# Transitions placed anew, routing weights in three buffers, and a memory attention with two buffers of turned tokens

**Profiler page.** How to read it: one execution, slowest core, us unless ns; L and a number is a source line. 1 busy time by engine, 2 the same in 40 slices (tenths; PEclk the granted TensorE clock), 3 DMA queues, 4 the chain that set the end, 5 groups by cost and what they waited for, 6 DMA issues and landing times.

```text
span 1149.8 us, 18125 instructions
## 1 busy us (share of the span) xinstructions
PE 1009.6 (88%) x6456; PEld 766.3 (67%) x6456; DVE 734.1 (64%) x1639; ACT 573.9 (50%) x1129; POOL 401.7 (35%) x519
## 2 busy tenths in 40 slices
PE   4799868999877997789999866799999979999998
PEld 3566537878766876665664655566655568888887
DVE  6477757557767555688887755876676254545554
ACT  3688754445334543136667432265566535544443
POOL 5524413344204434523223024324210133444443
PEclk9899989899999998779999988899999989999999
DMA  6946624474320467754521345834521153555553
GB/s 180 244 94 149 137 62 148 128 195 134 115 99 7 135 160 178 135 87 122 131 48 40 106 111 97 149 92 76 129 44 32 17 159 115 153 158 162 159 156 108
DMA packets 82067, 136.54 MB, mean 119 GB/s; under 512 B 11565, under 2 KB 40518, under 8 KB 79546
## 3 DMA queue, kind: packets, MB, share of 16 engines
q1 hardware_dynamic: 71034, 101.93, 30.0%
q0 software_dynamic: 10944, 33.45, 17.1%
HBM read 113.41 MB, written 22.97 MB: 119 GB/s over the span
## 4 chain that ended last, share of the span: by engine, by line
PE 56%; DVE 17%; DMA 9%; ACT 6%; POOL 5%; issue 5%; SPq 1%; DVEq 0%; ACTq 0%; POOLq 0%
PE psum L615 34%; PE psum L908 7%; DMA ff_w<-weights_out 6%; PE psum L875 6%; PE psum L884 5%; ACT probs L1057 2%; DVE nmx L1373 1%; DVE nmx L1370 1%; DVE psum L1975 1%; POOL keys L1120 1%; PE psum L834 1%; DVE ff_s L1970 1%; DVE nmx L1371 1%; DMA weights_out<-combine 1%; DVE probs L1464 1%
## 5 line engine op out<-in xcount | busy, mean ns | idle before, releaser
L615 PE MATMUL psum<-ff_xh,ff_wh 128*128 128x512 f32 x424 | 176.3, 416 | 25.8 <-POOL ff_wl L1931 16.9
L1059 ACT ACTIVATE probs<-psum 128x512 f32<-128x512 f32 x256 | 144.1, 597 | 76.6 <-PE psum L875 73.0
L875 PE MATMUL psum<-queries,keys 128*128 128x512 f32 x384 | 154.9, 434 | 11.4 <-ACT probs L1057 5.9
L615 PE MATMUL psum<-ff_xh,ff_wl 128*128 128x512 f32 x392 | 156.4, 399 | 0.0
L1970 DVE TENSOR_TENSOR ff_s<-psum,ff_w 128x512 f32<-128x512 f32 x98 | 67.6, 689 | 126.3 <-DMA ff_w<-weights_out 116.5
L1931 POOL TENSOR_TENSOR ff_wl<-ff_raw,ff_wh 128x512 fp32r<-128x512 f32 x92 | 119.0, 1295 | 70.8 <-ACT ff_wh L1883 70.1
L1872 ACT ACTIVATE ff_hh<-psum 128x512 fp32r<-128x512 f32 x114 | 67.9, 596 | 143.0 <-DVE psum L1975 142.2
L615 PE MATMUL psum<-ff_wh,ff_hh 128*128 128x256 f32 x456 | 131.4, 292 | 4.8 <-DVE ff_hl L1985 4.6
L884 PE MATMUL psum<-keys,queries 128*128 128x512 f32 x256 | 117.1, 474 | 17.4 <-DVE nmx L1371 8.8
L615 PE MATMUL psum<-ff_wh,ff_hl 128*128 128x256 f32 x456 | 130.6, 290 | 0.0
L1936 POOL TENSOR_TENSOR ff_wl<-ff_raw,ff_wh 128x256 fp32r<-128x256 f32 x92 | 68.7, 746 | 172.1 <-ACT ff_wh L1890 172.1
(11 more groups left out here) (263 smaller groups left out, 2173.0 us busy)
## 6 DMA issues: line engine op xcount, KB each, us to landing
ff_w<-weights_out SPq DMA_DIRECT2D x94, 256.0 KB
ff_raw<-in_ff SPq DMA_DIRECT2D x92, 256.0 KB, 4.1
ff_raw<-in_ff SPq DMA_DIRECT2D x106, 128.0 KB, 2.2
keys_out<-keys_turned SPq DMA_DIRECT2D x24, 512.0 KB, 3.7
keys<-keys_out POOLq DMA_DIRECT2D x48, 256.0 KB, 5.0
queries_out<-queries_turned SPq DMA_DIRECT2D x24, 256.0 KB, 3.5
keys<-keys_out POOLq DMA_DIRECT2D x48, 128.0 KB, 5.4
queries<-queries_out POOLq DMA_DIRECT2D x32, 192.0 KB, 4.0
```

The lines of the kernel that those rows point to most:

```text
L615: last = eng.matmul(dst, lhs[i](k), rhs[j](k), start=start and n == 0, stop=stop and n == groups * len(pairs) - 1, skip_group_check=True)
L875: then(eng.matmul(dst, kst[buf(c)][:, pair, kt * P:(kt + 1) * P], qst[buf(c)][:, :, pair, :], start=True, stop=True, skip_group_check=True ...
L1059: ins = eng.activation(dst, src, ACT.Exp, scale=SCALE)
```

**Timings so far.**

- Runs: 1157.52 us median (1154.7 to 1158.51, 3 runs)
- Profiled execution: 1151.56 us, its span 1149.8 us
- TensorE matmul (PE): 1009.6 us busy, 88% of the span
- VectorE (DVE): 734.1 us, 64%
- ScalarE (ACT): 573.9 us, 50%
- GpSimd (POOL): 401.7 us, 35%
- DMA: 136.54 MB, mean 119 GB/s
- Chain that ended last, by engine: PE 56%, DVE 17%, DMA 9% (`ff_w<-weights_out` alone 6%), ACT 6%, POOL 5%, issue 5%

**Computes.**

```python
def _L1_xattn_ref(hidden_states, memory_tokens, memory_mask):        # memory attention
    scores = jnp.einsum('bsd,bmd->bsm', hidden_states, memory_tokens) * scale      # scale = 1/16
    scores = jnp.where(memory_mask[:, None, :], scores, neg_inf)
    attn = jax.nn.softmax(scores, axis=-1)
    readout = jnp.einsum('bsm,bmd->bsd', attn, memory_tokens)
    return jnp.where(valid_b[:, None, None], readout, jnp.zeros_like(readout))

def _L1_ffn_ref(x, router_w, shared_gate, shared_up, shared_down, w_gate, w_up, w_down):
    shared = jax.nn.silu(xf @ shared_gate) * (xf @ shared_up) @ shared_down
    probs = jax.nn.softmax(xf @ router_w, axis=-1)
    topk_vals, topk_ids = jax.lax.top_k(probs, TOP_K)
    combine = zeros.at[arange(N)[:, None], topk_ids].add(topk_vals)
    gated = jax.nn.silu(jnp.einsum('nd,edf->enf', xf, w_gate))
    up = jnp.einsum('nd,edf->enf', xf, w_up)
    routed = jnp.einsum('ne,end->nd', combine, jnp.einsum('enf,efd->end', gated * up, w_down))
    return shared + routed

for l in range(4):
    x = x + tanh(g_xattn[l]) * _Ll_xattn_ref(_layernorm(x), ctx, ...)
    x = x + tanh(g_ffn[l]) * _Ll_ffn_ref(_layernorm(x), ...)
```

**Patch.** The feed-forwards keep three raw blocks instead of four, and three buffers of routing weights instead of two; the weights of tile n+1 are now asked for where those of tile n were, and ahead of the load of block n+3. The memory attention gets a second pair of buffers for turned tokens, so that batch 1 is normalized and turned during the first feed-forward and each later batch one round-pair ahead; the scale 1/16 is put on the turned tokens instead of on each maximum; the low halves of the contexts of batches 2 and 3 are made on GpSimd. GpSimd's clearing of the query stack of attention 2 becomes a hook in feed-forward 1. Several hooks, leads and sends move by one to three tiles, and FOLLOW puts routing earlier in attentions 0 and 3.

```diff
--- before.py
+++ after.py
@@ -70,7 +70,9 @@
 
 SU, SS, SD, SW = 0, D, D + 1, 2 * D + 1
 
-RAWS = 4
+RAWS = 3
+
+WEIGHTS = 3
 
 
 WQ, WK, WV, WO, WKI, WVI = range(6)
@@ -105,25 +107,26 @@
 
 
 HOOKS = [{0: [("late", "ot"), ("late", "oe")], 1: [("late", "wo")], 3: [("late", "wd"), ("late", "wr")],
-         4: [("late", "wn")], 5: [("statistics", 1), ("normal", 1)],
-         6: [("turn", 1), ("halves", 1)], 8: [("logits", 1), ("route", 1, 0), ("route", 1, 1)],
+         4: [("late", "wn")], 5: [("statistics", 1)], 6: [("normal", 1)],
+         7: [("turn", 1), ("halves", 1)], 9: [("logits", 1), ("route", 1, 0), ("route", 1, 1)],
          10: [("route", 1, 2)], 11: [("weights", 1)], 12: [("combine", 1)], 15: [("add", 0)],
          16: [("mem", "scale"), ("extra", 0), ("extra", 1)], 17: [("mem", "round")],
          18: [("mem", "diag"), ("mem", "whole")], 19: [("mem", "spread")], 20: [("mem", "normal")],
-         21: [("mem", "turn")], 22: [("mem", "context0")], 23: [("mem", "context1")],
-         24: [("mem", "mask")], 25: [("mem", "kept")]},
+         21: [("mem", "turn")], 22: [("mem", "context0"), ("mem", "spread1")],
+         23: [("mem", "context1"), ("mem", "normal1")], 24: [("mem", "mask"), ("mem", "turn1")],
+         25: [("mem", "kept")]},
          {-1: [("logits", 0), ("route", 0, 0), ("route", 0, 1), ("route", 0, 2)],
-         0: [("weights", 0), ("combine", 0), ("statistics", 1)], 1: [("normal", 1)],
+         0: [("weights", 0), ("combine", 0), ("extra", 0), ("statistics", 1)], 1: [("normal", 1)],
          2: [("turn", 1), ("halves", 1)], 3: [("logits", 1)], 4: [("route", 1, 0)],
          5: [("route", 1, 1)], 6: [("route", 1, 2)], 7: [("weights", 1)], 9: [("combine", 1)],
          11: [("add", 0)]},
          {0: [("late", "ot")], 1: [("late", "oe")], 2: [("late", "wo"), ("late", "wd")],
-         3: [("late", "wn")], 4: [("statistics", 1)], 5: [("normal", 1), ("extra", 0)],
-         6: [("turn", 1), ("halves", 1)], 9: [("add", 0)]},
+         3: [("late", "wn")], 4: [("statistics", 1)], 5: [("normal", 1)],
+         6: [("turn", 1), ("halves", 1)], 9: [("add", 0), ("extra", 0)]},
          {0: [("late", "ot"), ("late", "oe")], 1: [("late", "wo")], 2: [("late", "wd")],
-         3: [("statistics", 1), ("normal", 1)], 4: [("turn", 1)], 5: [("halves", 1)],
-         6: [("logits", 1)], 7: [("route", 1, 0)], 8: [("route", 1, 1)], 9: [("route", 1, 2)],
-         10: [("weights", 1)], 12: [("combine", 1)], 26: [("add", 0)]}]
+         3: [("statistics", 1)], 4: [("normal", 1)], 5: [("turn", 1)], 6: [("halves", 1)],
+         7: [("logits", 1)], 8: [("route", 1, 0)], 9: [("route", 1, 1)], 10: [("route", 1, 2)],
+         11: [("weights", 1)], 13: [("combine", 1)], 26: [("add", 0)]}]
 
 LEADS = {2: {9: [("au", 0), ("kt", 0, 0), ("kt", 0, 1), ("ke", 0, 0), ("ke", 0, 1), ("kw", 0)],
          12: [("ln", 0)], 13: [("lm", 0)], 14: [("kr", 0, 0), ("xt", 0), ("xe", 0)],
@@ -131,15 +134,15 @@
          16: [("tq", 0), ("qe", 0), ("qw", 0), ("ln", 1)],
          17: [("kt", 1, 0), ("ke", 1, 0), ("lm", 1)],
          18: [("kt", 1, 1), ("ke", 1, 1), ("xt", 1), ("xe", 1)]},
-         3: {7: [("au", 0), ("kp", 0, 0), ("sq", 0, 0), ("ms", 0, 0)],
-         8: [("kk", 0, 0), ("tk", 0, 0), ("te", 0, 0)],
-         10: [("kp", 0, 1), ("sq", 0, 1), ("ln", 0), ("ms", 0, 1), ("kk", 0, 1)],
-         11: [("tk", 0, 1), ("te", 0, 1), ("kw", 0), ("lm", 0)], 12: [("xt", 0), ("xe", 0)],
-         13: [("q", 0)], 14: [("sq", 0, 2), ("ms", 0, 2), ("kk", 0, 2), ("tq", 0), ("qe", 0)]}}
-
-SENDS = {2: [("kw", 14), ("qw", 18)], 3: [("kw", 15), ("qw", 15)]}
-
-MEMORY_HOOKS = {5: [("clear",), ("statistics", 0)], 7: [("normal", 0)], 8: [("turn", 0), ("halves", 0)]}
+         3: {7: [("kp", 0, 0), ("sq", 0, 0), ("ms", 0, 0)],
+         8: [("au", 0), ("kk", 0, 0), ("tk", 0, 0), ("te", 0, 0)],
+         10: [("kp", 0, 1), ("sq", 0, 1), ("ln", 0), ("ms", 0, 1), ("kk", 0, 1), ("lm", 0)],
+         11: [("xt", 0), ("xe", 0), ("tk", 0, 1), ("te", 0, 1), ("kw", 0)],
+         12: [("q", 0), ("sq", 0, 2), ("ms", 0, 2), ("kk", 0, 2)], 13: [("tq", 0), ("qe", 0)]}}
+
+SENDS = {2: [("kw", 14), ("qw", 18)], 3: [("kw", 13), ("qw", 13)]}
+
+MEMORY_HOOKS = {5: [("clear",)], 6: [("statistics", 0)], 7: [("normal", 0)], 8: [("turn", 0), ("halves", 0)]}
 
 
 UNITS_OF_BATCH = 2 * NH
@@ -191,7 +194,7 @@
 SUM_AFTER = {0: 5.6, 2: 7.8, 3: 4.6}
 
 
-FOLLOW = {0: (17.6, 4.6, 20), 2: (30.2, 9.2, 0), 3: (25.6, 9.2, 25.6)}
+FOLLOW = {0: (17.6, 4.6, 13), 2: (30.2, 9.2, 0), 3: (25.6, 9.2, 16)}
 
 
 
@@ -449,6 +452,7 @@
     ff_raw = at("ff_raw", PREG, [P, RAWS, BW])
     ff_wh = at("ff_wh", PREG + RAWS * BW * 4, [P, 2, BW], F32R)
     ff_wl = at("ff_wl", PREG + (RAWS + 2) * BW * 4, [P, 2, 3 * D], F32R)
+    ff_w2 = at("ff_w2", PREG + (RAWS + 4) * BW * 4, [P, HALF])
     pn = at("pn", KREG + 24576, [P, 2, M])
     pt_lo = at("pt_lo", KREG + 8192, [P, 2, KT, P], F32R)
     bias_raw = at("bias_raw", PREG + 16384, [P, NB, D])
@@ -488,7 +492,7 @@
             "xn": at(f"ff_xn{i}", SREG, [P, 4, D]),
             "xh": [at(f"ff_xh{i}{h}", k + 4096 * (h + 1), [P, KC, HALF], F32R) for h in range(2)],
             "xl": [at(f"ff_xl{i}", k + 12288, [P, KC, HALF], F32R), xl_second],
-            "s": at(f"ff_s{i}", q, [P, 2, HALF]), "w": at(f"ff_w{i}", q + 4096, [P, 2, HALF]),
+            "s": at(f"ff_s{i}", q, [P, 2, HALF]), "w": [at(f"ff_w{i}{n}", q + 4096 + 2048 * n, [P, HALF]) for n in range(2)] + [ff_w2],
             "hh": at(f"ff_hh{i}", q + 8192, [P, 2, HALF], F32R),
             "hl": at(f"ff_hl{i}", q + 12288, [P, 2, HALF], F32R),
             "first": [at(f"ff_first{i}{n}", q + 8192 + 4096 * n, [P, BW]) for n in range(2)]})
@@ -501,6 +505,8 @@
     xt_lo = sb("xt_lo", [P, KC, S], F32R)
     o_n = sb("o_n", [P, QT, D])
     ot_hi, ot_lo = xt_hi, xt_lo
+    mt_hi = [xt_hi, at("mt_hi", SREG + 8192, [P, KC, S], F32R)]
+    mt_lo = [xt_lo, at("mt_lo", SREG + 10240, [P, KC, S], F32R)]
     o_tmp = sb("o_tmp", [P, D])
     consts = sb("consts", [P, 8])
     is_img, not_img = (consts[:, 4 * i:4 * i + 4] for i in range(2))
@@ -1965,9 +1971,10 @@
 
             def weighted(n, slot):
 
-                eng.wait_ge(sems[f"d_fw{slot}"], (n // 2 + (ff_before(f, f"d_fw{slot}") + 1)) * 16)
+                s = n % WEIGHTS
+                eng.wait_ge(sems[f"d_fw{s}"], (n // WEIGHTS + (ff_before(f, f"d_fw{s}") + 1)) * 16)
                 w(eng, "f_sd", n + 1)
-                then(eng.tensor_tensor(ff_s[:, slot, :], psum[:, GATE_BANKS[slot], :], ff_w[:, slot, :], ALU.mult), "f_sw")
+                then(eng.tensor_tensor(ff_s[:, slot, :], psum[:, GATE_BANKS[slot], :], ff_w[s][:, :], ALU.mult), "f_sw")
 
             def gated(n, slot):
                 w(eng, "f_sw", n + 1)
@@ -2072,15 +2079,15 @@
         ones = 2 if SHARED_FIRST.get(f) else 0
 
         def load_weights(eng, n):
-            slot, h = n % 2, half_of(n)
-            w(eng, "f_sw", n - 1)
+            slot, h = n % WEIGHTS, half_of(n)
+            w(eng, "f_sw", n - WEIGHTS + 1)
             if n % tiles < ones:
-                eng.dma_start(ff_w[:, slot, :], a["one"].to_broadcast([P, HALF])).then_inc(sems[f"d_fw{slot}"], 16)
+                eng.dma_start(ff_w[slot][:, :], a["one"].to_broadcast([P, HALF])).then_inc(sems[f"d_fw{slot}"], 16)
                 return
             if n % tiles == ones:
                 eng.wait_ge(sems["d_wm"], weights_written(f, h))
             src = wm[f][h][bass.ds(n % tiles, 1), :, :].rearrange("one g (r c) -> (one g) r c", r=1)
-            eng.dma_start(ff_w[:, slot, :], src.to_broadcast([RUNS, RUN, HALF])).then_inc(sems[f"d_fw{slot}"], 16)
+            eng.dma_start(ff_w[slot][:, :], src.to_broadcast([RUNS, RUN, HALF])).then_inc(sems[f"d_fw{slot}"], 16)
 
         def sp_weights(eng):
             if f != 1:
@@ -2094,12 +2101,15 @@
 
         def sp(eng, first, last):
             for n in range(first, last + 1):
+                if not sign:
+                    if n == 2:
+                        load_weights(eng, n)
+                    if n + 1 == tiles:
+                        weights_out(eng, 1)
+                    if n + 1 < N:
+                        load_weights(eng, n + 1)
                 if 2 + RAWS <= n + 3 < N:
                     load_tile(eng, n + 3)
-                if not sign:
-                    load_weights(eng, n)
-                    if n == tiles - 1:
-                        weights_out(eng, 1)
 
         return pe, act, pool, dve, sp, sp_first, sp_weights
 
@@ -2109,6 +2119,8 @@
     def memory_pe(eng):
         def turn_x(b):
             wait(eng, "c_xn", b + 1)
+            if b == 1:
+                wait(eng, "q_sc", 1)
             wait(eng, "c_lo", b)
             for c in range(KC):
                 for qt in range(QT):
@@ -2121,8 +2133,8 @@
             wait(eng, "c_lo", b + 1)
             wait(eng, "c_pn", i - 1)
             dst = psum[:, 4 + i % 2, :]
-            passes(eng, dst, [lambda c: xt_hi[:, c, qt * P:(qt + 1) * P],
```

(70 more changed lines are left out.)

**Effect.** The edit saved 3.3% of the run time.

The changed kernel took 1119.63 us (median of 4 runs, 1114.69 to 1121.13) where the kernel before, run beside it, took 1156.86 us: a ratio of 0.967, 95% interval 0.964 to 0.971. On three of the five chips of the experiments it was run again, at 1121.0, 1123.26 and 1121.69 us against 1153.87, 1152.63 and 1153.65 us of before (0.971, 0.973 and 0.972). The gain is thus 37 us in the first measurement and 29 to 33 us in the later ones; the forecast was 24.5 us and a range that ended at 1119 us.

The account below looks back on a forecast made before the run. The prediction took TensorE to bound the kernel over most of its span, the change acting where TensorE runs short of work. It summed 8 + 4 + 8 + 6 - 1 = 25 us, from 1157.5 to say 1133 us, range 1119 to 1149.

Parts of the forecast that it names:

- single microseconds either way: 0: Placements other than the earlier routing for the last feed-forward: each moves single microseconds either way, priced at 0.
- Weights asked for ahead: Three buffers request routing weights a tile sooner, ahead of the block load: 8 us in the second feed-forward, 4 in the first.
- The memory attention: TensorE idles 12 of 51 us; turning ahead, fewer VectorE steps and context halves on GpSimd were to win 8 us.
- fit: About 3 us of VectorE's work moves into the first feed-forward, where VectorE is busy 91 of 141 us, and should fit.
- Transitions: Last feed-forward: earlier routing takes the weights' store (5.50 us) and part of the block load (4.37 us) off the chain: 6 us.
- Three raw blocks: The third raw buffer instead of a fourth shortens the lead of block loads: 1 us charged.
- The forecast's case for a slower kernel: Three raw buffers starve ScalarE's splits in the last feed-forward: 1 us on each of 50 tiles, some 1182 us; slower 0.05.

**Why the direction was right and the size was not.**

The forecast was 1133 us, a gain of 24.5; the kernel gained 37.2 us in the first measurement and 29.4 to 32.9 us in three later ones, where it took 1121.0 to 1123.3 us. Its time of 1119.6 us in the first measurement is at the very edge of the range of 1119 to 1149 us (the ratio times the time of before gives 1118.9). The largest causes of the gain are two of 8 us each: routing weights asked for a tile ahead, and one hook of GpSimd moved behind steps that were ready sooner than the data it splits.

**The step that failed.** The forecast gave the placements other than those at the start of the last feed-forward "single microseconds either way: 0". They were worth some 11 us. With only GpSimd's split of two weight matrices put back from tile 9 to tile 5 of feed-forward 2 the kernel took 1129.1 us against 1121.0 on the same chip: at tile 5 GpSimd waits 10.4 us for their load, and the square roots for the keys of attention 3, whose input is ready, start 7.3 us late behind it in its queue. The sign stood in the profile before: the load of 4.08 us was on the chain at 657.8 us, four steps of GpSimd followed it, and TensorE was idle 31 of 98.4 us in that transition. The forecast looked at the two feed-forwards ahead and not there. The hooks of feed-forward 3, placed one tile later, brought 3 us more there (228.8 us with them undone, 225.9 with them).

**The parts that had a price came out smaller, and that hid it in the sum.** Undone one at a time, the weights asked for ahead, the memory attention and the early routing were worth some 8, 3 and 1 us, 12 in place of the forecast's 25. The placements, priced at nothing, were worth 8 (the hook of feed-forward 2) and 6 us (the hooks of feed-forwards 0 and 3, of which 3 us are explained). That the direction was right and the size not further off is in part luck: two errors of opposite sign.

**Weights asked for ahead: the right place, too large.** 12 us were forecast over two feed-forwards, less 1 for the third raw block; undone, the whole of it cost 8 us of time, alone on the kernel before it gave 8 us. The gain lies in feed-forward 1, where VectorE's waits for routing weights fell from 27.8 to 7.2 us and TensorE's granted clock rose from 0.93 to 0.98. In feed-forward 0 the whole change gained 0.5 us, with the weights alone 3.2 us; what is turned ahead for the memory attention takes it back.

**The memory attention: right in place, under half in the end.** 8 us were forecast. It went from 44.8 to 37.4 us, 7.4 us. But the forecast let the moved steps of VectorE "fit" into feed-forward 0, because that engine was busy only 91 of 141 us; with the whole part undone feed-forward 0 was 3.4 us shorter, and the kernel lost only some 3 us of time (1124.2 against 1119.6 to 1123.3). A share of busy time did not say that there was room at that place.

**Transitions: 6 us forecast for the last one, 7.4 found.** With routing late again in attentions 0 and 3 the start of feed-forward 3 has the store (5.50 us) and the block load (5.59 us) on its chain again. What was not foreseen is the price of the same move in attention 0: routed at step 13 that attention ended at 163.0 to 167.7 us, routed at step 20 at 159.1 to 161.6 us in five profiles of six. With step 20 there and the last feed-forward's store sent earlier the kernel took 1114.9 us beside 1121.7 on the same chip; the earlier store alone changed nothing (1121.7 against 1119.6 to 1123.3). With the early step the granted clock near the end of attention 0 was mostly lower (0.65 to 0.86, against 0.78 to 1.00), but why the attention takes longer is open.

**Three raw blocks: charged 1 us, never measured by themselves, and a danger that was not the one named.** No run has four raw blocks with the new order of requests. With three blocks, two buffers of weights and the requests in their old order the kernel took 1450.7 us: each tile's weights were asked for only after the split of that same tile, 8.0 us a tile. With three blocks and three buffers, so that the weights are asked for a tile sooner but still behind the load, it took 1138.2 us, and with the request ahead of the load 1123.3. The forecast's case for a slower kernel named splits that starve; the real danger was a ring: the block load waits in SyncE's queue for a split of the tile that runs, the weights of that tile stand behind it, and the tile can't end without them. Asking a tile sooner opens it, and the place ahead of the load brings the other 15 us.

**The sum.** The single undoings add up to 26 of the 29 to 33 us: 8, 3, 8, 1 and 6. Four of the five were compared with the changed kernel on other chips or are within its spread, and single medians spread by 1 to 2 us, so the rest is not attributed. By stretches of one execution each the whole is there: 19.8 us less in the memory attention with feed-forward 1, 10.8 in feed-forward 3, 7.1 from feed-forward 2 to the end of attention 3, 0.5 in feed-forward 0, and 5.4 us more up to the end of attention 0 and 0.3 in attention 2, together 32.5 us. That the first measurement found 37.2 us was not seen again.

**What to carry to other kernels.**

When an engine's queue holds a step whose data a DMA has still to bring, look at what stands behind it: moving one such step was worth as much as the rewritten prefetch. A buffer count and the order and lead of requests in the issuing queue are one decision: with one block buffer less, a wait moved in front of every request behind it and closed a ring of 8 us a tile, where the changed kernel needs about 4.5. Before pricing transfers on the chain as a loss, set the busy time of the limiting engine beside them; here 12 us of transfers and the splits behind them on the chain stood beside 0.7 us of idle TensorE. And run each part undone on the same chip as the whole: stretches of one kernel moved by up to 5.6 us between executions, as much as several of the parts.

**What the runs showed of the hardware that was not expected.**

TensorE's granted clock at one place of a kernel moved from execution to execution. With routing seven steps earlier, the stretch from 145 to 158 us in attention 0 ran at 0.65 to 0.86 of full speed in fourteen profiles, and at 0.78 to 1.00 in the six with late routing. In the changed kernel these were 61 matmuls in 9.73 us of busy time, where the kernel before did 74 in 8.74 us. In that profile the fall came behind 10 us in which TensorE was busy throughout, and before the first small routing step on the chain; in another profile of the same kernel it came 5 us later, behind 5 us in which TensorE was busy 2.6. What causes it is open. In feed-forward 1 the clock went from 0.93 to 0.98 as the waits fell, and 5.0 of the 12.4 us gained there are busy time.
